# Loading the value rows of a pair of heads in two halves, one in each body, in a fused attention and expert kernel

### Which function is being tuned?

```python
q, k, v = split(xn @ w_qkv.T)                     # 4 x 16 heads, 1024 tokens, 8 elements
idx = clip(j - i, -31, 31) + 31                   # 63 distances
attn = q*scale @ k.T
attn += take(q*scale @ rpe_k_table, idx) + take(k*scale @ rpe_q_table, idx).T
attn = softmax(attn)
out = attn @ v
S = segment_sum(attn, idx)                        # weights summed by distance
out += S @ rpe_v_table                            # the value rows of a head
x = x + (out @ w_proj.T + b_proj) + experts(xn)   # top 6 of 64, and a shared expert
```

### What does the change do?

Before, body h with even h loads the whole of the value rows of heads h and h+1. After, each pair's rows are loaded in two halves one pair ahead: body h with even h loads the first half for heads h+2 and h+3, and body h+1 the second half. The place that they go to was used by heads h-2 and h-1, so the loads wait for `y_psum` to reach n-2, where n is the first head of the next pair. The pairs at 0 and at 30 (the first one behind the experts' stage) have both halves loaded in their own body.

```diff
+            def value_rows(h, part):
+
+                n = SPAN * HD // 2
+                own = toe_d[bass.ds(place(h)[1], 1), 0:SPAN, :].rearrange("a v d -> a (v d)")
+                sp.dma_start(TOE[:, h // 2 % 2, :, :].rearrange("p a b -> p (a b)")[:, n * part:n * part + n],
+                             rows(own, own.offset + n * part, [[HD, P], [1, n]])).then_inc(toe_in, 16)
...
-                if on(0) and fresh(h):
-                    wait(sp, y_psum, h - 2)
-                    own = toe_d[bass.ds(place(h)[1], 1), 0:SPAN, :].rearrange("a v d -> a (v d)")
-                    sp.dma_start(TOE[:, h // 2 % 2, :, :].rearrange("p a b -> p (a b)"),
-                                 rows(own, own.offset, [[HD, P], [1, SPAN * HD]])).then_inc(toe_in, 16)
+                if h in (0, hm):
+                    value_rows(h, 0)
+                    value_rows(h, 1)
+                if 0 <= h and h + 2 - h % 2 < HEADS and h + 2 - h % 2 != hm:
+                    n = h + 2 - h % 2
+                    wait(sp, y_psum, n - 2)
+                    value_rows(n, h % 2)
...
-                        pe.wait_ge(toe_in, 16 * sum(fresh(k) for k in range(h)))
+                        pe.wait_ge(toe_in, 32 * sum(fresh(k) for k in range(h)))
```

### What does the profiler show before the change?

One profiled execution on the slowest core, in us unless ns is written; L12 is line 12 of the kernel. 1 busy time (PEld: TensorE's weight loads), 2 busy tenths in 40 slices (PEclk: granted clock), 3 DMA queues, 4 the chain that ended last, 5 costly groups with the idle time before them and its releaser, 6 DMA issues. The chain is left out here.

```text
span 1507.3 us, 67693 instructions
## 1 busy us (share of the span) xinstructions
PE 1327.1 (88%) x29626; PEld 913.8 (61%) x29626; DVE 1029.2 (68%) x2081; ACT 794.5 (53%) x1408; POOL 799.7 (53%) x1000
## 2 busy tenths in 40 slices
PE   2685599889999989988999999999999999999987
PEld 1352256666666666666678666766666666666656
DVE  7684478678778877878744566676666666767752
ACT  1342246556556656655631455665665565656544
POOL 3453535344444444445643366666666566666723
PEclk9898569999999999999965599999999799999979
DMA  4544566566666656665554467667666565776541
GB/s 98 139 142 140 176 197 204 177 191 189 188 184 192 189 179 185 190 192 178 182 174 127 129 186 198 184 193 196 188 197 190 161 189 150 199 203 184 147 105 58
DMA packets 167037, 258.84 MB, mean 172 GB/s; under 512 B 33965, under 2 KB 89382, under 8 KB 166743
## 3 DMA queue, kind: packets, MB, share of 16 engines
q1 hardware_dynamic: 155270, 247.68, 54.5%
q0 software_dynamic: 11472, 6.83, 3.5%
HBM read 144.35 MB, written 112.37 MB: 170 GB/s over the span
## 5 line engine op out<-in xcount | busy, mean ns | idle before, releaser
L1412 DVE TRANSPOSE_TENSOR_REDUCE tops<-PS 128x16 f32<-128x512 f32 x1024 | 706.5, 707 | 269.9 <-PE PS L715 248.1
L1102 ACT ACTIVATE PT<-PS 128x512 f32<-128x512 f32 x1024 | 585.9, 596 | 408.9 <-PE PS L715 404.5
L715 PE MATMUL PS<-Qs,Ks 73*32 73x512 bf16 (+29 forms) x11904 | 676.4, 327 | 69.1 <-issue 22.4
L715 PEld LDWEIGHTS PS<-Qs,Ks 73*32 73x32 bf16 (+1 forms) x11904 | 304.8, 99 | 260.2 <-ACT PT L1102 61.7
L715 PE MATMUL PS<-PT,Vst 128*9 128x256 f32 (+7 forms) x7552 | 338.6, 291 | 10.7 <-issue 10.1
L715 PE MATMUL PS<-WT,eye 96*32 96x96 bf16 (+2 forms) x4352 | 286.0, 209 | 4.6 <-issue 4.3
L634 POOL COPY WP<-PT 128x768 f32<-128x768 f32 x128 | 112.6, 879 | 279.0 <-ACT PT L1102 182.9
L715 PEld LDWEIGHTS PS<-PT,Vst 128*9 128x9 f32 x7552 | 187.1, 93 | 80.8 <-issue 17.9
L715 PEld LDWEIGHTS PS<-WT,eye 96*32 96x32 bf16 x4352 | 179.2, 101 | 32.0 <-issue 7.8
L669 POOL TENSOR_TENSOR dq_s<-dq_s,ajp 128x508 f32<-128x508 f32 x128 | 144.9, 1152 | 0.0
L675 POOL TENSOR_TENSOR ajp<-dq_s,ajp 128x1016 bf16<-128x1016 f32 x64 | 138.5, 2164 | 5.2
(11 more groups left out here) (200 smaller groups left out, 1162.0 us busy)
## 6 DMA issues: line engine op xcount, KB each, us to landing
aj_d<-ajp SPq DMA_DIRECT2D x64, 768.0 KB
WT<-aj_d SPq DMA_DIRECT2D x192, 256.0 KB, 4.2
dq_d<-dq_e SPq DMA_DIRECT2D x64, 512.0 KB
dq_s<-dq_d SPq DMA_DIRECT2D x64, 512.0 KB
TOE<-toe_d SPq DMA_DIRECT2D x32, 768.0 KB, 6.7
q_stack<-PT SPq DMA_DIRECT2D x24, 256.0 KB, 2.5
Qs<-q_stack SPq DMA_DIRECT2D x64, 96.0 KB
Ks<-k_stack SPq DMA_DIRECT2D x64, 96.0 KB
```

The source lines that it names most:

```text
L715: return pe.matmul(o, l, r, start=start, stop=stop, skip_group_check=True)
L1102: act.activation(PT[:, TILE + N * J + 512 * half:TILE + N * J + 512 * half + 512], PS[:, 2 + u % 2, :], ACT.Exp).then_inc(s2_read, 1)
L1412: dve.tensor_reduce(tops[:, (h + 1) % 2, 16 * (s % 2):16 * (s % 2) + 16, s // 2], PS[:, s % 2, :].rearrange("p (c i) -> p c i", i=TILE), A ...
```

### How long did it take before?

| | before |
|---|---|
| median of 3 runs | 1511.12 us |
| the profiled execution, its own time | 1509.16 us |
| its span | 1507.3 us |
| mean granted TensorE clock | 0.911 |
| TensorE matmul busy | 1327.1 us (88%) |
| VectorE busy | 1029.2 us (68%) |
| ScalarE busy | 794.5 us (53%) |
| GpSimd busy | 799.7 us (53%) |
| queue of SyncE's transfers, share of 16 DMA engines' span | 54.5% |
| value rows, TOE<-toe_d | 32 transfers of 768.0 KB, median 6.7 us from issue to landing |

### What was predicted before the run?

The prediction took TensorE as busy nearly all the time in the attention bodies, stopped from outside only by SyncE's single order of issues. It summed 1511 + 96 - 11 to 1596 us and predicted 1595 us, range 1540 to 1635.

### What happened to the run time?

Change in run time: +11.0%.

The change makes the kernel slower: 1688.76 us median of 4 runs (1671.46 to 1701.38) against 1512.59 us (1493.65 to 1520.98). Some executions of either kernel run one to two per cent longer than the rest at a lower clock; ratios here compare only the fast ones, and the profiled execution of the kernel after is a slower one, so sums over its trace lie a per cent or so above the ratio. The ratio is 1.110, with a 95% interval of 1.095 to 1.125. The profiled execution took 1701.38 us with a span of 1699.6 us.

What follows compares the result with a forecast made beforehand.

Steps and rivals of the forecast that it cites:

- the place, the rhythm and the direction: SyncE's wait for slot 13 in even bodies, about 10 us, loss once a pair; slower by over 2% at 0.87.
- what the lateness costs: Maxima issued 4 to 4.7 us later in even bodies; 30 pairs at about 3.2 us, 96 us in all.
- slack: Before the maxima's first reader in slot 6, up to 1 us of their delay was taken to cost nothing.
- 3.5 to 4.5 us until the dq load may be issued: In even bodies, the time the dq store takes before SyncE may issue the dq load, about 1087.3 us.
- a stop of TensorE at its own length: Maxima's delay less slack stops TensorE 3 to 4 us, with little to fill the hole; about 3.2 us a pair.
- 11 us of gain from evener traffic: Shorter TensorE waits in bodies without a whole load ahead of the dq store, taken as 11 us saved.
- which transfer stops TensorE first: The late maxima, first read in slot 6 near 1091.7 us, were to stop TensorE for 3 to 4 us.

### Why it became slower, and where the prediction was right and wrong

**The main cause.** The kernel runs one body of 16 slots for each head, and SyncE issues nearly every transfer of a body in one order. The change put a wait into the middle of this order, in every second body, that is met only late in the same body, when the product of slot 13 has ended. Behind it stand the store and the load of dq (the load is needed in slot 5 of the next body) and the load of the row maxima (needed in its slot 6). With that wait alone added to the kernel before, it took 1665.3 us, 1.107 times before, against 1.110 for the whole change. With the same wait moved to the end of SyncE's body, the kernel took 1490.4 us, 0.991 times before. SyncE stood at the wait for 253.2 us, in 29 bodies, and TensorE then stopped for the late dq load or the late maxima. The Trainium skill, DMA: Bandwidth & Descriptors, section "Anatomy of one DMA — SWDGE (gpsimd) path", says that a transfer's semaphore wait happens on the issuing sequencer before dispatch, not in the DMA engines; the trace agrees, as the transfers behind the wait were issued only once it was met (the dq store 0.43 us behind the half load).

**Right: the place, the rhythm and the direction.** The prediction had SyncE standing for about 10 us in even bodies only, with nothing lost in odd ones. Measured were 8.7 us per wait, and in the stretch from the end of slot 13 of an odd body to the next end 18.37 us against 18.52 us before.

**Wrong in size: what the lateness costs.** The prediction had the maxima issued 4 to 4.7 us later, took up to 1 us of slack off and counted 3.2 us a pair, 96 us in all. The maxima were 5.2 us later in the mean (from 5.89 to 11.10 us behind the end of slot 13). A part of the difference is the dq store: the prediction gave it 3.5 to 4.5 us until the dq load may be issued, and it took 5.0 us. With the clock held up by spare matmuls and SyncE as late as in the changed kernel, the time was 1.086 times before: about 129 us on 1505, or 4.4 us for each of 29 pairs. This is an estimate with an error either way. The spare matmuls took 5.6 us a pair, about 1 us more than the waits that they fill, which makes it too high. The clock was at 0.50 for 44 us of the bodies in that run and for 83 us before, which makes it too low. The slack is not shown to be what was wrong: 5.2 us late and 4.4 us paid would leave 0.8 us of it.

**Wrong: a term that the sum didn't have.** The prediction priced a stop of TensorE at its own length, and had nothing for the clock. Behind each stop of 3 us or more for the dq load in the bodies the granted clock stood at 0.50, for 3 to 24 us. The work there ran slowly: in the profiled execution TensorE was busy 1438.4 us for the instructions that took 1327.1 us before. Not all of it reached the end, since some of it ran while other things were waited for. Filling the stops, with all of the lateness kept, brought the ratio from 1.110 down to 1.086, about 36 us, a miss as large as that of the lateness (129 us in place of 96); as the filling ran over, the clock may cost more than that. The two intervals (1.095 to 1.125 and 1.076 to 1.095) only just part, so the size is rough; the direction is borne out by the stretch behind the maxima's issue, 13.65 us before, 15.89 us after, and 12.88 us with the stops filled. The Trainium skill, TensorE: Matmul & The Clock Gate, section "What's actually happening", says that the default is the throttled state and that activity releases it. The trace agrees that the clock falls behind a stop (0.94 in the stretch of the stop, 0.50 in the next). That activity releases it, this stretch shows only late: the clock stayed at 0.50 for 20 us with TensorE busy 3.3 to 4.0 us of every 4 us, and was full in the next 4 us.

**Not seen in the changed kernel: 11 us of gain from evener traffic.** The prediction took 11 us off for halves in place of a whole load ahead of the dq store. With the wait alone and the load whole the kernel took 1.107 times before, with the halves 1.110, so no gain shows there. In the changed kernel the dq store's way to the dq load was 5.0 us in even bodies, against 5.3 us before; the half load now stands directly ahead of the store. A gain of about this size shows only where the wait does no harm: with the two halves in the pair's own bodies the kernel took 0.994 times before (0.989 to 1.000), and with the wait last in the body 0.991 times (0.987 to 0.995). The place right ahead of the store has a price of its own: with the first half there and no wait, the kernel took 1.022 times before. Why that does not add to the wait's cost stays open.

Together: the prediction's sum was 96 less 11, so 85 us. The measured loss is about 165 us (0.110 times 1505), of which some 129 us are the lateness and 36 us the clock, by the run with filled stops.

**Partly wrong: which transfer stops TensorE first.** The prediction named the maxima in slot 6. The changed kernel waited 93 us in the bodies for the dq load in slot 5 and 38.1 us for the maxima. With the wait alone, without a half load ahead of the dq store, it was 49.9 us (58.0 us less 8.1 us at the start) and 71.4 us, for the same time within the intervals. So it mattered little to the time which of the two is named; why it did not is not shown.

### What carries over to other kernels?

Before a load is moved earlier, look at what its new wait is met by, and at everything that stands behind it in the same queue. The price of the wait is the lateness of the most urgent transfer behind it, not that of the load itself, and the same wait placed last in the body cost nothing here. Price a stop of TensorE at more than its length when it is near 3 us: read the granted clock in the stretch behind a stop of that length, and add what the matmuls there take longer. And take the delay over many bodies and not from one: in the pair that the prediction worked from, the maxima went 5.3 us behind slot 13, where the mean was 5.89 us.

### What did the runs show of the hardware that was not expected?

- In the changed kernel's trace, after a stop of 3.2 us the clock stood at 0.50 from 1153 to 1173 us, with TensorE busy in 19.1 of those 20 us. Behind a stop of 3.40 us that ended at 447.4 us it was as long, and behind one of 3.59 us that ended at 1200.3 us it was 3.4 us only, so stops of the same length have different prices.
- Spare f32 matmuls of the identity with unused results held the clock: 0.941 in the mean over the kernel, against 0.834 to 0.858 in the executions without them. With 8.1 us of them a pair instead of 5.6 us the gain was gone: 1.124 times before, against 1.086 with 5.6 us and 1.110 with none.
